# Expert tiles turned by transposing DMAs in place of TensorE, in a gated cross-attention and routed FFN kernel

### What is the reference?

```python
def reference(x, ctx_1024, fside_BxS2_0, g_xattn, g_ffn, ...):
    # x (2, 1024, 256) f32; 77 context keys; 16 heads of 64
    x = x + jnp.tanh(g_xattn[0]) * _L0_xattn_ref(_layernorm(x), ctx_1024, ctx_1024, fside_BxS2_0, Wq, Wk, Wv, Wo)
    x = x + jnp.tanh(g_ffn[0]) * _L0_ffn_ref(_layernorm(x), wr, br, w1, b1, w2, b2)
    return x

def _L0_ffn_ref(x, wr, br, w1, b1, w2, b2):      # 8 experts, 256 -> 1024 -> 256
    expert_id = jnp.argmax(jnp.einsum('bsh,he->bse', x, wr) + br, axis=-1)
    h = gelu(jnp.einsum('bsh,ehf->ebsf', x, w1) + b1[:, None, None, :])
    y = jnp.einsum('ebsf,efh->ebsh', h, w2) + b2[:, None, None, :]
    return jnp.einsum('ebsh,bse->bsh', y, one_hot(expert_id))
```

### What does the change do?

The first three expert tiles are turned as before. From tile 3 on, ScalarE writes the normalised rows in float16 (`xh16`) from the loaded row, VectorE subtracts that from its float32 rows to give `xl16`, and ScalarE's queue issues four transposing DMAs a tile (two halves of `xh16`, two of `xl16`) into `fxh` and `fxl`, which now have four buffers. TensorE waits for the DMAs and no longer transposes. `w1c` is no tensor of its own any more but lies over the first half of `stage`, and the first copy into it waits until the pieces there are split.

```diff
@@ -65,6 +65,8 @@
     SEMS = 4
     AHEAD = 3
     COPIED = 10
+    BY_DMA = 3
+    TURNS = 4
     ctx = ExitStack()
     with ctx:
         def sb(name, shape, dt):
@@ -193,13 +195,15 @@
         b2t = sbi("b2t", [P, NE, D], F32)
         rr = sbi("rr", [P, RING, RW], F32)
         xnf = sbi("xnf", [P, 2, D], F32)
-        fxh = sbi("fxh", [P, 2, DK, P], F16)
-        fxl = sbi("fxl", [P, 2, DK, P], F16)
+        fxh = sbi("fxh", [P, TURNS, DK, P], F16)
+        fxl = sbi("fxl", [P, TURNS, DK, P], F16)
+        xh16 = sbi("xh16", [P, 2, D], F16)
+        xl16 = sbi("xl16", [P, 2, D], F16)
         hid = sbi("hid", [P, 2, FC, P], F32)
         hh = sbi("hh", [P, 2, FC, P], F16)
         hl = sbi("hl", [P, 2, FC, P], F16)
         yo = sbi("yo", [P, OUTS, D], F32)
-        w1c = sbi("w1c", [P, 2, WE], F16)
+        w1c = stage[:, 0, :].bitcast(F16).rearrange("p (r n) -> p r n", r=2)
         inner.close()
 
         ps = [ctx.enter_context(nc.psum_tensor(f"ps{i}", [P, 512], F32)) for i in range(8)]
@@ -293,6 +297,9 @@
         f_hh = sem("f_hh")
         f_hl = sem("f_hl")
         f_y = sem("f_y")
+        f_hi = sem("f_hi")
+        f_lo = sem("f_lo")
+        f_tr = [sem(f"f_tr{i}") for i in range(TURNS)]
         f_pre = sem("f_pre")
         f_t1 = sem("f_t1")
         f_last = sem("f_last")
@@ -346,6 +353,19 @@
 
         def fhas(s, lag):
             return 0 <= s - lag < NT
+
+        def turned_by_dma(eng, t):
+            if t >= BY_DMA:
+                eng.wait_ge(f_tr[t % TURNS], 2 * DK * 16 * ((t - BY_DMA) // TURNS + 1))
+
+        def turn_by_dma(eng, t):
+            eng.wait_ge(f_hi, t - BY_DMA + 1)
+            eng.wait_ge(f_lo, t - BY_DMA + 1)
+            wait(eng, f_h, 2 * (t - TURNS + 1))
+            for rows, cols in ((xh16, fxh), (xl16, fxl)):
+                for k in range(DK):
+                    eng.dma_start_transpose(cols[:, t % TURNS, k, :], rows[:, t % 2, k * P:(k + 1) * P])\
+                        .then_inc(f_tr[t % TURNS], 16)
 
         def experts(eng):
             regs = [eng.value_load(qtab[0:1, q:q + 1], min_val=0, max_val=NE ** DIGITS - 1) for q in range(QP)]
@@ -486,6 +506,8 @@
             expert = experts(sp)
 
             def copy_high(t):
+                if t == COPIED:
+                    sp.wait_ge(w_lo, NP - 1)
                 if t < FPEEL:
                     sp.wait_ge(w_hi, 2 * (2 * expert(t) + 1))
                 wait(sp, f_h, 2 * (t - 1) if t >= COPIED + 2 else 0)
@@ -690,11 +712,19 @@
             expert = experts(act)
 
             def fbody(s, par):
-                if fhas(s, 1):
+                if BY_DMA <= s < NT:
+                    turn_by_dma(act, s)
+                if BY_DMA <= s + 1 < NT:
+                    t, r = s + 1, rr[:, (s + 1) % RING, :]
+                    act.wait_ge(ld_r[t % SEMS], 16 * (t // SEMS + 1))
+                    turned_by_dma(act, t - 2)
+                    act.activation(xh16[:, t % 2, :], r[:, 0:D], ACT.Identity, bias=r[:, D + 1:D + 2],
+                                   scale=r[:, D:D + 1]).then_inc(f_hi, 1)
+                if 0 <= s - 1 < BY_DMA:
                     t = s - 1
                     act.wait_ge(f_xt, t + 1)
-                    wait(act, f_h, 2 * (t - 1))
-                    act.activation(fxh[:, 1 - par, :, :].rearrange("p k m -> p (k m)"), ps[1 - par][:, 0:D],
+                    wait(act, f_h, 2 * (t - TURNS + 1))
+                    act.activation(fxh[:, t % TURNS, :, :].rearrange("p k m -> p (k m)"), ps[1 - par][:, 0:D],
                                    ACT.Copy).then_inc(f_xh, 1)
                 if fhas(s, 2):
                     t = s - 2
@@ -871,7 +901,7 @@
                     ins.then_inc(f_xt, 1)
 
             def fbody(s, par):
-                if fhas(s, 0) and not fhas(s, 2):
+                if s < 2:
                     for k in range(DK):
                         turned(s, k)
                 if fhas(s, 4):
@@ -885,7 +915,9 @@
                         pe.wait_ge(w_lo, 2 * e_in + 1)
                     if s - 2 >= COPIED:
                         pe.wait_ge(w_cp[par], 16 * ((s - COPIED) // 2))
-                    pe.wait_ge(f_xl, s - 2 + 1)
+                    if s - 2 < BY_DMA:
+                        pe.wait_ge(f_xl, s - 2 + 1)
+                    turned_by_dma(pe, s - 2)
                 for c in range(FC):
                     half, low = c // (FC // 2), c % (FC // 2)
                     if fhas(s, 2):
@@ -898,7 +930,7 @@
                             high = w1c[:, par, at:at + P] if t >= COPIED else part_of(e_in, at, P)
                             low_part = part_of(e_in, WE + at, P)
                             for i, (w, r) in enumerate(((high, fxh), (high, fxl), (low_part, fxh))):
-                                ins = pe.matmul(dst, w, r[:, par, k, :],
+                                ins = pe.matmul(dst, w, r[:, t % TURNS, k, :],
                                                 start=(k == 0 and i == 0), stop=(k == DK - 1 and i == 2))
                         if low == FC // 2 - 1:
                             ins.then_inc(f_h, 1)
@@ -917,7 +949,7 @@
                                             stop=(c == FC - 1 and i == 1))
                         if c == FC - 1:
                             ins.then_inc(f_y, 1)
-                    if fhas(s, 0) and fhas(s, 2) and c in (6, 7):
+                    if 2 <= s < BY_DMA and c in (6, 7):
                         turned(s, c - 6)
                 if s == FPEEL - 1:
                     pe.wait_ge(w_lo, NP)
@@ -1156,10 +1188,18 @@
 
             def normal(t):
                 r = rr[:, t % RING, :]
-                wait(dve, f_xt, t - 1)
+                wait(dve, f_xt, min(t - 1, BY_DMA))
+                wait(dve, f_lo, t - 1 - BY_DMA)
                 dve.wait_ge(ld_r[t % SEMS], 16 * (t // SEMS + 1))
                 dve.tensor_scalar(xnf[:, t % 2, :], r[:, 0:D], r[:, D:D + 1], r[:, D + 1:D + 2],
                                   ALU.mult, ALU.add).then_inc(f_xn, 1)
+
+            def low_rows(t):
+                dve.wait_ge(f_hi, t - BY_DMA + 1)
+                dve.wait_ge(f_xn, t + 1)
+                turned_by_dma(dve, t - 2)
+                dve.tensor_tensor(xl16[:, t % 2, :], xnf[:, t % 2, :], xh16[:, t % 2, :],
+                                  ALU.subtract).then_inc(f_lo, 1)
 
             def fbody(s, par):
                 if fhas(s, 5):
@@ -1177,9 +1217,11 @@
                     normal(0)
                 if fhas(s, 1):
                     t, r = s - 1, rr[:, (s - 1) % RING, :]
+                if 0 <= s - 1 < BY_DMA:
+                    wait(dve, f_h, 2 * (t - TURNS + 1))
                     dve.wait_ge(f_xh, t + 1)
-                    dve.tensor_tensor(fxl[:, 1 - par, :, :].rearrange("p k m -> p (k m)"), ps[1 - par][:, 0:D],
-                                      fxh[:, 1 - par, :, :].rearrange("p k m -> p (k m)"),
+                    dve.tensor_tensor(fxl[:, t % TURNS, :, :].rearrange("p k m -> p (k m)"), ps[1 - par][:, 0:D],
+                                      fxh[:, t % TURNS, :, :].rearrange("p k m -> p (k m)"),
                                       ALU.subtract).then_inc(f_xl, 1)
                 if s - 1 in AT_FSTEP:
                     low_of_piece(AT_FSTEP[s - 1])
@@ -1187,12 +1229,15 @@
                     if t == 0:
                         dve.wait_ge(ld_b2, 16)
                     dve.wait_ge(f_xn, t + 1)
+                    wait(dve, f_hi, t - BY_DMA + 1)
                     dve.scalar_tensor_tensor(r[:, 0:D],
                                              b2t[:, :, :].rearrange("p e d -> p (e d)")[:, bass.ds(expert(t) * D, D)],
                                              gates[:, 3:4], r[:, 0:D], ALU.mult, ALU.add).then_inc(f_pre, 1)
                     dve.tensor_copy(ids[:, t, :], r[:, D + 2:D + 3]).then_inc(f_id, 1)
                 if s + 1 < NT:
                     normal(s + 1)
+                if BY_DMA <= s + 1 < NT:
+                    low_rows(s + 1)
                 if 0 <= s - 2 < NT - 1:
                     t = s - 2
                     dve.wait_ge(f_ge, 2 * (t + 1))
```

### Where does the old version spend its time?

The page is one execution under the profiler, slowest core; times in us unless marked ns, Lnnn a source line. Parts: engine busy times, 40 slices in busy tenths (PEclk is TensorE's granted clock), DMA queues, the critical chain, the costliest instruction groups (busy, mean ns, idle before and its releaser), DMA issues.

```text
span 353.8 us, 9138 instructions
## 1 busy us (share of the span) xinstructions
PE 313.1 (89%) x2824; PEld 250.3 (71%) x2824; DVE 260.1 (74%) x726; ACT 217.6 (62%) x851; POOL 158.8 (45%) x142
## 2 busy tenths in 40 slices
PE   4999998889999999999986229999999999999990
PEld 3898765668788888887765118777778888888850
DVE  2699753798989999899957525999995757567551
ACT  1368478997979999999920136686844544454420
POOL 8153021333544444444533402258885546455452
PEclk9999999999999999999989557999999999999997
DMA  5950150312314131414144335465433333433200
GB/s 183 364 199 1 42 198 0 129 65 93 126 56 149 48 151 30 152 42 154 30 151 143 127 105 181 137 236 185 165 121 119 150 137 139 157 104 134 81 11 0
DMA packets 26387, 42.39 MB, mean 120 GB/s; under 512 B 2986, under 2 KB 20614, under 8 KB 26214
## 3 DMA queue, kind: packets, MB, share of 16 engines
q1 hardware_dynamic: 20805, 34.69, 28.2%
q0 software_dynamic: 2016, 4.63, 3.7%
q10 hardware_dynamic: 3520, 2.49, 2.5%
HBM read 29.56 MB, written 6.34 MB: 101 GB/s over the span
## 4 chain that ended last, share of the span: by engine, by line
PE 44%; DVE 30%; ACT 10%; issue 5%; DMA 5%; SPq 2%; POOL 2%; DVEq 0%; ACTq 0%; POOLq 0%
PE ps L901 16%; PE ps L916 15%; ACT WALL L646 6%; DVE ptl L1112 5%; DVE mx L1031 5%; DVE WALL L403 4%; PE ps L841 2%; DMA WALL<-in_L_xattn_Wk_dram 2%; PE ps L777 2%; DMA stage<-in_L_ffn_w_dram 2%; ACT WALL L396 2%; DVE xn L1086 1%; PE ps L807 1%; PE ps L869 1%; DVE row L1048 1%
## 5 line engine op out<-in xcount | busy, mean ns | idle before, releaser
L646 ACT ACTIVATE WALL<-ps,nb 128x77 f32<-128x77 f32 x256 | 79.0, 362 | 13.6 <-DVE nb L1038 13.6
L707 ACT ACTIVATE hid<-ps,b1c 128x128 f32<-128x128 f32 x184 | 52.6, 374 | 51.6 <-PE ps L901 51.5
L901 PE MATMUL ps<-fxh,WALL 128*128 128x128 f16 x528 | 82.2, 225 | 0.5 <-DVE fxl L1181 0.3
L582 POOL TENSOR_TENSOR hl<-hid,hh 128x1024 f16<-128x1024 f32 x22 | 46.7, 2125 | 59.0 <-DVE hh L1200 59.0
L916 PE MATMUL ps<-WALL,hh 128*128 x184 | 69.1, 380 | 0.8 <-DVE yo L1174 0.8
L565 POOL TENSOR_TENSOR WALL<-WALL,rz 128x1232 f32<-128x1232 f32 x16 | 36.0, 2250 | 68.2 <-DVE rz L1099 68.2
L646 ACT ACTIVATION_READ_ACCUMULATOR WALL<-ps,nb 128x1 f32 x256 | 62.1, 244 | 0.0
L901 PEld LDWEIGHTS ps<-fxh,WALL 128*128 x528 | 50.0, 101 | 9.9 <-issue 3.3
L916 PE MATMUL ps<-WALL,hl 128*128 x184 | 49.9, 273 | 0.0
L807 PE MATMUL ps<-WALL,xth 128*128 128x462 f16 (+1 forms) x192 | 48.5, 336 | 0.4 <-ACT WALL L646 0.4
L841 PE MATMUL ps<-vwh,pth 128*128 128x256 f16 x160 | 44.4, 277 | 1.1 <-DVE row L1048 1.0
(11 more groups left out here) (147 smaller groups left out, 663.4 us busy)
## 6 DMA issues: line engine op xcount, KB each, us to landing
stage<-in_L_ffn_w_dram SPq DMA_DIRECT2D x16, 1024.0 KB, 5.2
w1c<-WALL SPq DMA_DIRECT2D x13, 512.0 KB, 3.0
rr<-rowbuf SPq DMA_DIRECT2D x23, 130.0 KB, 2.1
WALL<-in_x_dram SPq DMA_DIRECT2D x4, 512.0 KB, 11.1
xr<-in_x_dram ACTq DMA_DIRECT2D x16, 128.0 KB, 2.0
WALL<-in_L_xattn_Wq_dram SPq DMA_DIRECT2D x1, 1024.0 KB, 10.2
WALL<-in_L_xattn_Wv_dram SPq DMA_DIRECT2D x1, 1024.0 KB, 10.8
WALL<-in_L_xattn_Wo_dram SPq DMA_DIRECT2D x1, 1024.0 KB, 11.4
```

The source lines that it names most:

```text
L582: pool.tensor_tensor(hl[:, par, :, :], hid[:, par, :, :], hh[:, par, :, :], ALU.subtract).then_inc(f_hl, 1)
L646: ins = act.activation(probs[:, par, h * KEYS:(h + 1) * KEYS], S[g][:, (h - h0) * KEYS:(h - h0 + 1) * KEYS], ACT.Exp, bias=nb[:, h:h + 1], ...
L707: ins = act.activation(hid[:, par, cc, :], ps[2 + 2 * par + g][:, c * P:(c + 1) * P], ACT.Gelu, bias=b1c[:, bass.ds(e * FC + cc, 1)], scal ...
L901: ins = pe.matmul(dst, w, r[:, par, k, :], start=(k == 0 and i == 0), stop=(k == DK - 1 and i == 2))
```

### How long did it take before?

| what | before |
|---|---|
| median of three runs | 354.86 us |
| the profiled execution's own time / its span | 355.52 / 353.8 us |
| busy TensorE, VectorE, ScalarE, GpSimd | 89%, 74%, 62%, 45% |
| expert steps with weights still being split, 240 to 250 us: TensorE, VectorE, ScalarE busy | 9.98, 9.79, 7.43 us |
| expert steps later, 280 to 290 us: TensorE, VectorE, ScalarE busy | 10.00, 7.08, 4.21 us |
| granted TensorE clock from 220 to 340 us | 1.00 |
| mean share of the DMA engines, 280 to 290 us | 0.38 |

### What did the forecast say?

TensorE was taken to set the pace, with ScalarE's queue overtaking it at 5.9 us a step against 5.5; the excess, with landing delays, was some 7 us over 20 tiles: 362 us, from 351 to 388.

### What happened to the run time?

New time over old: 1.0899, so slower.

The changed kernel takes 386.83 us, the median of four runs (384.3 to 388.23), against 354.85 us: a ratio of 1.0899, 95% interval 1.0834 to 1.0964, or 32 us more. The forecast, 362 us, had the side right and the size wrong: it saw 7 us of the 32.

The account below looks back on a forecast made before the run.

Parts of the forecast that it names:

- What is gained: TensorE, expert steps: two transposes fewer in each of 20 tiles, 0.2 us a step, 4.0 us at most; 2.7 us counted.
- The engine that would decide: ScalarE, late 5.5 us step: four DMA issues join its queue; the design pays while one transposing issue stays under 0.7 us.
- the size of an issue: ScalarE's queue: one transposing issue guessed at 0.8 us, between two and three plain ones of 0.334 us.
- The sum of a step: ScalarE, late step: issues 3.2 us plus computing 2.7 us make 5.9 us, 0.4 us over 5.5.
- The steps with weight work: ScalarE, steps still converting weights: another 1.9 us of work, so the excess would be nearer 0.6 us a step.

### Why was the prediction wrong in size?

The forecast was 362 us, 7 more than before; the kernel took 386.8, 32 more.

- **What is gained.** It said that two TensorE transposes a tile are 0.2 us of a step that TensorE bounds, 4 us in all at most. The size was right: with half of the transposing DMAs, from tile 10 on, a late step took 5.28 us against 5.5. But that gain never reached the time: that kernel took 354.3 us against 354.1, as TensorE waited 1.9 us at its start. With all four DMAs a tile TensorE no longer set the pace, so there was nothing to gain.
- **The engine that would decide.** It named ScalarE, with the DMA issues in its queue, as the engine that may hold the step up. That was right: with plain DMAs in place of the transposing ones, everything else kept, the time was 356.9 us; with two transposing DMAs a tile instead of four, 357.2 us; with four, 386.8 us. The first two hold the queue equally long, 2.6 us a tile, and four transposing ones hold it for 5.4 us. But it also said that the design pays while one issue takes under 0.7 us, and that holds for the late steps alone: the plain ones took 0.6 us, and the kernel was still 2.3 us slower than before. It lost 3.7 us in the step of the start and 2.2 us from step 8 to 12, and the late steps gave some 3 us back.
- **The step that failed: the size of an issue.** It guessed 0.8 us, between two and three plain ones, with no row behind it. The trace has 1.25 us at the median and 1.34 us on average, on ScalarE's queue and on SyncE's alike, and 1.27 us at the median with half as many of them. Four are 5.4 us, nearly the whole of a 5.5 us step. Issued from SyncE's queue the same DMAs gave 389.1 us, so moving them off the computing engine in this way was no help; the order of SyncE's work has a part in that time, and how large it is stays open.
- **The sum of a step.** It added the issues and all of ScalarE's computing, 3.2 + 2.7 us. The late steps have another sum: ScalarE's float16 copy (0.60 us, where the one it replaces took 0.40), VectorE's difference (0.42 us) and the handing over are 1.3 us, the four issues behind them 5.5 us on average, 6.8 us together. The GELUs are not in it: they are handed over before the issues begin and run beside them. Not seeing VectorE's part and counting the GELUs partly cancel.
- **The steps with weight work.** It saw 1.9 us more on ScalarE there and took an excess of 0.6 us a step. That does not follow from its terms: 5.9 + 1.9 = 7.8 us are 2.2 more than the 5.6 that steps 4 to 12 took before ((269.08 - 223.96) / 8), and 13 x 0.4 + 7 x 0.6 would be 9.4 us in all, not 7. They took 7.4 us each, 1.8 more. In them VectorE, busy with its share of the weights, makes its difference later: in one the copy starts at 248.45 us and the first issue at 250.35, 1.9 us on, where the late step has 1.2.
- **What it didn't see: the start.** ScalarE takes its work in order, and at the first transposing step the high part of the last tile turned by TensorE waits behind four issues. TensorE stood idle for 5.7 us, and its granted clock was 0.66 in 220 to 230 us instead of 1.00. The same wait was 3.1 us with plain DMAs and with half of the transposing ones, 4.2 us with the change from tile 10 on, and 1.9 us with half of them from tile 10 on. Whether another order of these two would give it back was not tried.
- **The new place of the weight copies.** It gave this no term; alone it took 355.1 us against 354.6, ratio 1.0013 (0.9987 to 1.0038). Right.

The main cause, then: each of the 80 transposing DMAs holds the queue that issues it for 1.25 us at the median, 5.4 us a tile on average, and the next tile's copy can't start before they are issued. With the copy and the difference ahead of them that makes a late step 6.8 us instead of 5.5. Taking half of the DMAs away, or making them plain, removes 30 of the 32 us. By steps, the kernel was 10 us behind at its step 4 (233.91 against 223.96 us), 23.7 us at step 12 (292.73 against 269.08), and gathered 1.3 us in each of the nine steps after that, 35.6 us in all; the end gave 3.6 us back.

### What carries over to other kernels?

A DMA issue is work of the engine that issues it, though no table of busy time shows it: before moving work to DMAs, measure how long one issue of that very kind holds the queue, and add it up against the step, with what must be done on any engine before the first issue and behind the last. Two transposing issues a step cost 2.6 us in all here and four cost 32 us; how long the queue was held, not the bytes, decided. And where an engine takes its work in order, look at the step in which the old way hands over to the new one: the last piece of old work must not stand behind the first of the new.

### What did the runs show of the hardware?

- A transposing DMA of 128x128 float16 from SBUF to SBUF held the issuing queue for 1.23 to 1.27 us at the median (1.10 to 2.5 us; 1.34 us on average), on ScalarE and on SyncE; a plain one of the same 32 KB, SBUF to SBUF, 0.58 to 0.62 us; a plain one of 128 KB from HBM in the attention steps 0.334 us. So a plain issue has no one price either. What makes single issues 2 us and more was not settled.
- In the use of DMA engines the two kinds were alike: their queue took 5.6% of sixteen engines with the transposing ones and 5.9% with the plain ones, or 21.6 us of a span of 385.8 and 20.9 us of one of 354.0. The Trainium skill's page "Advanced Engine Details and Errata", section "X-Bar Transpose (TRN2)", has transpose DMAs as fast as regular ones. For the engines these shares agree; for the issuing queue they don't, 1.25 against 0.6 us, and there the measurement decides.
- ScalarE's queue runs ahead of its computing: a transposing issue started at 301.15 us, while five GELUs, which stand ahead of it in the queue, ran from 301.22 to 302.63.
